# Attention and experts on one core: first weights in two parts, first x by tiles, a 0/1 matrix moved to VectorE

**Profile.** How to read it: one execution, slowest core, us unless ns; L and a number is a source line. 1 busy time by engine, 2 the same in 40 slices (tenths; PEclk the granted TensorE clock), 3 DMA queues, 4 the chain that set the end, 5 groups by cost and what they waited for, 6 DMA issues and landing times.

```text
span 1017.5 us, 20311 instructions
## 1 busy us (share of the span) xinstructions
PE 961.6 (95%) x7200; PEld 770.5 (76%) x7200; DVE 718.2 (71%) x2005; ACT 655.8 (64%) x1904; POOL 339.9 (33%) x333
## 2 busy tenths in 40 slices
PE   3889997789999999999999999999999999998997
PEld 2656775668888878888788887888888778776775
DVE  4888799446776576665766656666566778877885
ACT  3756566887676756676566766677666765665761
POOL 0331122223224234342343423444221434333343
PEclk9999999989999999999999999999999999999999
DMA  6586323451424434554355553546434433433233
GB/s 200 166 307 252 123 99 131 136 191 33 135 85 135 147 110 155 162 176 150 112 154 158 177 160 114 154 146 177 158 113 145 126 115 103 143 84 97 88 100 99
DMA packets 65412, 142.78 MB, mean 140 GB/s; under 512 B 7776, under 2 KB 40288, under 8 KB 63520
## 3 DMA queue, kind: packets, MB, share of 16 engines
q1 hardware_dynamic: 52880, 92.19, 27.9%
q0 software_dynamic: 12432, 49.29, 16.4%
HBM read 104.76 MB, written 36.70 MB: 139 GB/s over the span
## 4 chain that ended last, share of the span: by engine, by line
PE 79%; issue 7%; DVE 7%; ACT 4%; POOL 2%; DMA 1%; SPq 0%; DVEq 0%; POOLq 0%; ACTq 0%
PE PS L662 14%; PE PS L704 13%; PE PS L663 12%; PE PS L664 12%; PE PS L695 12%; PE PS L685 12%; PE PS L812 2%; DVE PS L1242 1%; ACT ohB L890 1%; PE PS L804 1%; DVE acc L1329 1%; DVE acc L995 1%; ACT ohB L894 1%; ACT pp L933 1%; POOL rstd L1347 1%
## 5 line engine op out<-in xcount | busy, mean ns | idle before, releaser
L933 ACT ACTIVATE pp<-PS,nmax 128x128 f32<-128x128 f32 (+3 forms) x512 | 263.1, 531 | 124.7 <-DVE nmax L1242 124.7
L1242 DVE CUSTOM_DVE_ANT_0 PS<-PS,maskw 128x128 f32<-128x128 f32 (+3 forms) x512 | 232.8, 525 | 5.9 <-PE PS L685 5.9
L1398 POOL TENSOR_TENSOR yy<-yf,yy 128x512 fp32r<-128x512 f32 x63 | 83.4, 1323 | 315.4 <-ACT yy L849 315.4
L695 PE MATMUL PS<-ident,pp 128*128 128x128 f32 x1280 | 166.4, 276 | 5.2 <-ACT pt L849 5.2
L685 PE MATMUL PS<-qk 64*128 64x256 f32 (+2 forms) x1536 | 146.4, 335 | 13.5 <-DVE qk L1228 8.4
L695 PEld LDWEIGHTS PS<-ident,pp 128*128 128x128 f32 x1280 | 141.4, 141 | 21.3 <-issue 9.8
L704 PE MATMUL PS<-pt,vv 128*64 128x512 f32 (+3 forms) x1024 | 152.0, 439 | 0.4 <-ACT pp L933 0.4
L704 PEld LDWEIGHTS PS<-pt,vv 128*64 128x64 f32 x1024 | 67.9, 136 | 91.5 <-issue 72.8
L685 PEld LDWEIGHTS PS<-qk 64*128 64x128 f32 x1536 | 113.2, 189 | 30.6 <-issue 10.1
L1248 DVE COPY pt<-PS 128x384 f32<-128x384 f32 (+1 forms) x192 | 113.3, 591 | 13.4 <-PE PS L695 13.3
L933 ACT ACTIVATION_READ_ACCUMULATOR pp<-PS,nmax 128x1 f32 x512 | 107.8, 211 | 0.0
(11 more groups left out here) (169 smaller groups left out, 2094.9 us busy)
## 6 DMA issues: line engine op xcount, KB each, us to landing
rb<-rr_scratch SPq DMA_DIRECT2D x128, 128.0 KB, 3.4
wr<-wm_scratch SPq DMA_DIRECT2D x16, 768.0 KB, 5.5
y_scratch<-acc SPq DMA_DIRECT2D x39, 256.0 KB
acc<-in_x SPq DMA_DIRECT2D x16, 512.0 KB, 5.5
wm_scratch<-hh SPq DMA_DIRECT2D x10, 768.0 KB, 4.0
xs_scratch<-wr SPq DMA_DIRECT2D x7, 1024.0 KB, 5.0
xs<-xs_scratch SPq DMA_DIRECT2D x7, 1024.0 KB, 4.8
xn_scratch<-acc SPq DMA_DIRECT2D x8, 512.0 KB, 3.0
```

Source lines behind the costliest of these rows:

```text
L695: done = e.transpose(o, pp[:, i % 4, P_AT[t] + 128 * kt:P_AT[t] + 128 * kt + 128], ident[:, :])
L933: e.activation(pp[:, b, P_AT[t]:P_AT[t] + n], g[:, at:at + n], ACT.Exp, scale=-1.0, bias=nmax[:, b, t:t + 1], accum_out=rs[:, i % 4, 2 * t ...
L1242: e.tensor_tensor_reduce(o, o, maskw[:, 512 - n:512], -1.0, 3e38, ALU.add, ALU.min, accum_out=nmax[:, b, t:t + 1]).then_inc(v_max, 1)
L1398: e.tensor_tensor(yy[:, i % 2, 1, :], yf[:, :], f32(yy[:, i % 2, 0, :]), ALU.subtract).then_inc(g_yl, 1)
```

**Old kernel.**

| | us |
|---|---|
| median of 3 runs | 1018.9 |
| the runs | 1015.6, 1018.9, 1021.94 |
| the profiled execution | 1019.62 |
| its span, first to last instruction | 1017.5 |
| busy in the span: TensorE, VectorE, ScalarE, GpSimd | 961.6, 718.2, 655.8, 339.9 |
| mean granted clock of TensorE | 0.988 |

**Computes.**

```
xn  = layernorm(x)
q   = xn @ w_q;  lat = xn @ w_kv_down;  k, v = split(lat @ w_kv_up)      # 16 heads of 64
att = softmax(causal(q @ k.T / 8)) @ v @ w_out
s   = sigmoid(xn @ gate_w.T + lb_bias)                                   # 8 experts, best 2 per token
w   = top2 weights of s, normalised
moe = sum over e, for its tokens: silu(xn @ G[e].T) * (xn @ U[e].T) @ D[e].T * mean(w of e)
out = x + att + moe + shared_expert(xn)
```

**Modification.** Weights go in the parts d, kA, qA, vA, qB, kB, vB: A is the first 256 columns (of both halves of q), which serve pairs 0 and 1 (v: heads 0 to 3), B the other 768. kA and qA are split before x is transposed, vA after the first query, the B parts after the second value piece (u = -1.3 to -1.1). x of batch 0 is loaded in four tiles with a semaphore each; statistics and transposes wait tile by tile. Gate weights, mask, bias and `kc` are issued by ScalarE. Gate weights and mask are converted after vA's split. `ohB` is written by two VectorE instructions per step. Transposed probabilities of heads 7 to 21 are all evicted by ScalarE. Some lags and bank estimates change; `split_moe` starts 0.6 units later.

```diff
+WEIGHT_PARTS = ("d", "kA", "qA", "vA", "qB", "kB", "vB")
+BUSY_HEADS = range(7, 22)
-LAG = {"ys": 3, "exp": 3, "pt": 3, "y": 2, "yh": 3, "yl": 8, "q": 1, "k": 3, "sg": 2, "h": 1, "hh": 4, "hl": 9,
-       "bt": 0, "rr": 6, "rb": 9, "max": 1}
+LAG = {"wm": 5, "ys": 7, "exp": 3, "pt": 3, "y": 0, "yh": 4, "yl": 8, "q": 0, "k": 3, "sg": 2, "h": 1, "hh": 4,
+       "hl": 9, "bt": 0, "rr": 6, "rb": 8, "max": 1}
...
-      "scale": -2.2, "rows": -1.6, "first": 54.0, "last": 176.0, "split": -1.3, "experts": 23.0, "shared0": 17.0,
+      "scale": -2.2, "rows": -1.6, "first": 54.0, "last": 176.0, "split": -0.7, "experts": 23.0, "shared0": 17.0,
...
-        "out_part": 1, "down": 2, "recip_rows": 3, "block_rows": 4}
+        "out_part": 1, "down": 2, "recip_rows": 2, "block_rows": 3}
...
-    at(-9.9, "split_w", "k")
-    at(-8.9, "split_w", "v")
+    for u, name in ((-8.5, "vA"), (-1.3, "qB"), (-1.2, "kB"), (-1.1, "vB")):
+        at(u, "split_w", name)
...
     put("norm_scale", 0)
+    put("split_w", "kA")
+    put("split_w", "qA")
     for c in range(2):
         put("norm_rows", 0, c)
         tick()
-    put("split_w", "q0")
-    put("split_w", "q1")
...
+        def on_scalar(i, j):
+            return (i + j) % 2 == 0 or i in BUSY_HEADS
...
         def sync_program(e):
             w = Waits(e)
-            e.dma_start(x_in(0), rows128(x[0])).then_inc(d_xin[0], 16)
+            for t in range(4):
+                e.dma_start(x_in(0)[:, t, :], x[0, 128 * t:128 * t + 128, :]).then_inc(d_x0[t], 16)
             e.dma_start(ident[:, :], consts[:, 0:128]).then_inc(d_ident, 16)
-            e.dma_start(gw[:, :, :], gate_w).then_inc(d_gw, 16)
-            e.dma_start(lb[:, :], lb_bias).then_inc(d_lb, 16)
-            e.dma_start(kc[:, :], consts[:, 384:672]).then_inc(d_kc, 16)
-            e.dma_start(hf[:, 0, :], consts[:, 800:1312]).then_inc(d_mask, 16)
-            for name in ("d", "q0", "q1", "k", "v"):
-                if name == "q0":
-                    w.wait_ge(d_xin[0], 16)
+            for name in WEIGHT_PARTS:
...
-                    w.wait_ge(v_wlo, whi_at["v"])
+                    w.wait_ge(v_wlo, whi_at["vB"])
                 e.dma_start(xr_w, w_moe[SPLIT_ORDER[q]]).then_inc(d_wmraw, 16)
...
-                    w.wait_ge(v_wlo, whi_at["q1"])
+                    w.wait_ge(v_wlo, whi_at["qA" if p < 2 else "qB"])
...
-                    w.wait_ge(v_wlo, whi_at["k"])
+                    w.wait_ge(v_wlo, whi_at["kA" if p < 2 else "kB"])
...
-                    w.wait_ge(v_wlo, whi_at["v"])
+                    w.wait_ge(v_wlo, whi_at["vB" if g4 else "vA"])
...
                     for t in range(4):
+                        w.wait_ge(v_xn, 4 * i + t + 1)
                         done = e.transpose(g[:, t * 128:t * 128 + 128], x_in(i)[:, t, j * 128:j * 128 + 128], ident[:, :])
...
-                    w.wait_ge(v_sel, i + 1)
-                    w.wait_ge(a_sel, i + 1)
+                    w.wait_ge(v_sel, 3 * i + 3)
...
         def scalar_program(e):
             w = Waits(e)
+            e.dma_start(gw[:, :, :], gate_w).then_inc(d_gw, 16)
+            e.dma_start(hf[:, 0, :], consts[:, 800:1312]).then_inc(d_mask, 16)
+            e.dma_start(lb[:, :], lb_bias).then_inc(d_lb, 16)
+            e.dma_start(kc[:, :], consts[:, 384:672]).then_inc(d_kc, 16)
...
-                    for n in range(4 * i, 4 * i + 4):
-                        e.activation(ohB[:, i % 2, n % 4, :], iota[:, 0:2 * NBLK], ACT.Abs, bias=hi[:, n:n + 1],
-                                     scale=-1.0).then_inc(a_abs, 1)
...
-                        last = e.activation(ohB[:, i % 2, n % 4, :], ohB[:, i % 2, n % 4, :], ACT.Relu,
-                                            bias=token[:, n % 32:n % 32 + 1], scale=-float(TOKENS))
...
+                    if i == "vA":
+                        w.wait_ge(d_gw, 16)
+                        e.tensor_copy(gwH[:, :, :], gw[:, :, :]).then_inc(v_cst, 1)
...
+                        e.tensor_copy(maskw[:, :], hf[:, 0, :]).then_inc(v_cst, 1)
...
+                    o, n = ohB[:, i % 2, :, :], 4 * i % 32
+                    e.tensor_tensor(o, iota[:, 0:2 * NBLK].unsqueeze(1).to_broadcast([128, 4, 2 * NBLK]),
+                                    hi[:, 4 * i:4 * i + 4].unsqueeze(2).to_broadcast([128, 4, 2 * NBLK]),
+                                    ALU.is_equal).then_inc(v_sel, 1)
+                    w.wait_ge(v_sel, 3 * i + 2)
+                    e.tensor_tensor(o, o, token[:, n:n + 4].unsqueeze(2).to_broadcast([128, 4, 2 * NBLK]),
+                                    ALU.mult).then_inc(v_sel, 1)
```

More of the change, by code:

```diff
@@ L298, in attention_moe_kernel @@
         part_d = nc.dram_tensor("part_scratch", [TOKENS, C], F32)
+        d_x0 = [new_sem(f"d_x0{i}") for i in range(4)]
         d_xin = [new_sem(f"d_xin{i}") for i in range(2)]
         d_ident, d_mask, d_gw, d_lb, d_kc = (new_sem("d_" + n) for n in ("ident", "mask", "gw", "lb", "kc"))
-        d_wraw = {n: new_sem("d_wraw_" + n) for n in ("d", "q0", "q1", "k", "v")}
+        d_wraw = {n: new_sem("d_wraw_" + n) for n in WEIGHT_PARTS}
         d_wout = new_sem("d_wout")
@@ L363, in attention_moe_kernel @@
                     fixed[NBATCH - 1, piece[2] // 2] = added[piece]
-        whi_at = {n: i + 1 for i, n in enumerate(("d", "q0", "q1", "k", "v"))}
+        whi_at = {n: i + 1 for i, n in enumerate(WEIGHT_PARTS)}
         group_of = {k: item[-1] for k, item in enumerate(items)}
@@ L435, in attention_moe_kernel @@
         xr_w = xr[:, :, :].rearrange("p a n -> p (a n)")[:, 0:768]
[L436 to L442, removed]
+        raw_k, raw_q = acc[:, 0, :, :].rearrange("p t n -> p (t n)"), pp[:, 2:4, 0:1024]
+        raw_v, q_in = xr[:, :, :].rearrange("p a n -> p (a n)"), w_q.rearrange("p (c n) -> p c n", c=2)
+        raw_w = {"d": (rb[:, 0:256], w_kvd) + tuple(a[:, :, :].rearrange("p c n -> p (c n)") for a in (wdH, wdL))}
+        for part, n in (("A", slice(0, 256)), ("B", slice(256, 1024))):
+            raw_w["k" + part] = raw_k[:, n], w_kvu[:, n], wkH[:, n], wkL[:, n]
+            raw_w["q" + part] = raw_q[:, :, n], q_in[:, :, n], wqH[:, :, n], wqL[:, :, n]
+            raw_w["v" + part] = raw_v[:, n], w_kvu[:, 1024 + n.start:1024 + n.stop], wvH[:, n], wvL[:, n]
         rank, steps, below, jc, pcol, iota, token = (kc[:, i:j] for i, j in (
@@ L478, in xs_ready, with x_loaded @@
             return (v_xtl, 2) if b < 1 else (d_xs, 16 * b)
+        def x_loaded(b, t):
+            return (d_xin[b % 2], 16 * ((b + 1) // 2)) if b else (d_x0[t], 16)
         def scaled(b):
@@ L508, in exps @@
             return 8 * P + (1 + 2 * h, 2 + 2 * h, 5 + h, 7 + h)[t]
+        def on_scalar(i, j):
+            return (i + j) % 2 == 0 or i in BUSY_HEADS
         def pt_evictor(i, j):
-            n = sum((a + b) % 2 == (i + j) % 2 for a in range(i + 1) for b in range(3 if a < i else j + 1))
-            return (i + j) % 2 == 0, n
+            n = sum(on_scalar(a, b) == on_scalar(i, j) for a in range(i + 1) for b in range(3 if a < i else j + 1))
+            return on_scalar(i, j), n
         def pt_done(i, j):
-            on_scalar, n = pt_evictor(i, j)
-            return (a_pt if on_scalar else v_pt), n
+            scalar, n = pt_evictor(i, j)
+            return (a_pt if scalar else v_pt), n
         def pt_part(i, j):
@@ L578, in sync_program @@
                     moe_load(0)
-                elif kind == "split_moe" and lag == 8:
+                elif kind == "split_moe" and lag == LAG["wm"] + 3:
                     s = i % 2
@@ L858, in scalar_program @@
                     copy(out_w(i)[1], acc[:, 0, :, :].rearrange("p t n -> p (t n)")).then_inc(a_wo, 1)
-                elif kind == "split_moe" and lag == 5:
+                elif kind == "split_moe" and lag == LAG["wm"]:
                     s = i % 2
@@ L882, in scalar_program @@
                     e.activation(rv("s"), lgf, ACT.Exp, scale=-1.0).then_inc(a_sig, 1)
[L883 to L888, removed]
-                    for n in range(4 * i, 4 * i + 4):
-                        e.activation(ohB[:, i % 2, n % 4, :], iota[:, 0:2 * NBLK], ACT.Abs, bias=hi[:, n:n + 1],
-                                     scale=-1.0).then_inc(a_abs, 1)
-                    for n in range(4 * i, 4 * i + 4):
-                        w.wait_ge(a_abs, n + 1)
-                        last = e.activation(ohB[:, i % 2, n % 4, :], ohB[:, i % 2, n % 4, :], ACT.Relu,
-                                            bias=token[:, n % 32:n % 32 + 1], scale=-float(TOKENS))
-                    last.then_inc(a_sel, 1)
                 elif kind == "latent" and lag == 0:
@@ L1351, in gpsimd_program @@
                                     ALU.subtract).then_inc(g_wo, 1)
-                elif kind == "split_moe" and lag == 6:
+                elif kind == "split_moe" and lag == LAG["wm"] + 1:
                     s = i % 2
```

20 lines of the change are left out of this document (8 added, 12 removed).

**Predicted.** TensorE was taken to bound the kernel (busy 95%), with open time before 241 us, where DVE, then ACT, bound stages 2 and 3. Sum: 1019.6 - 0.3 - 3.0 - 10.5 = 1005.8 us, range 997 to 1016.

**After the run.** Faster: a run takes 0.9% less time than it did.

| | before | after |
|---|---|---|
| median of 15 runs each | 1019.03 | 1009.39 |
| lowest and highest | 1015.54, 1022.34 | 1006.88, 1016.68 |
| the profiled execution | 1019.62 | 1010.27 |
| its span | 1017.5 | 1008.5 |

The ratio is 0.991, interval 0.9893 to 0.9927. The prediction was 1005.8 (997 to 1016). The median lies in the range, 3.6 us above the forecast, but the sum's terms did not each come out; the stages tell it.

The account below looks back on a forecast made before the run.

Parts of the forecast that it names:

- The start: Up to the second scores: first scores 5.0 us earlier, then given back behind three splits; -0.3 us, bounds -5.0 and +2.
- start kept: Rival at the start: the key's low part isn't held up by the splits, giving -5.0 us, 1001.1 us in all; chance 0.10.
- From there to 122 us: From the second scores to 122 us: same work in nearly the same order, 0 us, bounds -3 and +3.
- Evictions of heads 7 to 21 to ACT: Stage 2 (122.06 to 172.17 us, DVE the bound): moving evictions relieves DVE, -3.0 us, bounds 0 and -6.8.
- The 0/1 matrix: Stage 3 (172.17 to 240.74 us, ACT the bound): work moves to DVE, stage 58 us, -10.5 us, bounds 0 and -16.3.
- The collision: Rival in stage 3: wide instructions wait for GpSimd, 6.3 us on DVE; gain only -4.2, 1012.1 us; chance 0.18.
- The rule weighed in the forecast: For the wide instructions: DVE instructions with two SBUF inputs and GpSimd ones reading SBUF hold a shared read port exclusively.
- Lags and bank estimates: PE-bound middle: cost nothing; rival, banks promised too early, 0.35 us in each of 64 pairs, 1028 us, chance 0.09.
- PE-bound again: Rival: DVE's token waits vanish, stage 3 near 53.5 us (-15), stage 2 gives -5; 999.3 us, chance 0.13.

Follow-up runs that it names:

- E1: The changed kernel with the splits qB, kB, vB moved behind the low part of pair 1's key on VectorE: 1008.23 us, ratio 0.991.
- E2: The changed kernel with qB and kB split while TensorE makes the latent, v's parts while it makes the query: 1004.43 us, ratio 0.9879.
- E5: The changed kernel with the 0/1 matrix (ohB) written by ScalarE again, evictions of heads 7 to 21 still on ScalarE: 1022.46 us, ratio 1.0044.
- E8: The changed kernel with ohB on ScalarE and alternating evictions as before, only the start and lags staying changed: 1020.92 us, ratio 1.0038.
- E3: The changed kernel with evictions of heads 7 to 21 alternating between ScalarE and VectorE again: 1019.12 us, ratio 1.0006.
- E10: The kernel before with only the evictions of heads 7 to 21 put on ScalarE: 1019.34 us, ratio 1.0008.
- W: The part of the change that writes ohB by two wide VectorE instructions per step; alone in the kernel before: 1015.64 us, ratio 0.9968.
- E6: The kernel before with only ohB's two wide VectorE instructions put in: 1015.64 us, ratio 0.9968.
- E: The part of the change that puts all evictions of heads 7 to 21 on ScalarE; alone in the kernel before: 1019.34 us, ratio 1.0008.
- E4: The changed kernel with the lags and bank estimates of the kernel before: 1010.49 us, ratio 0.9921.
- S: The rest of the change, start and lags, without wide instructions and evictions on ScalarE; alone: 1020.92 us, ratio 1.0038 against the kernel before.
- E7: The changed kernel with the low part of the ten expert weights made by VectorE in place of GpSimd: 1009.16 us, ratio 0.9909.

**Why the prediction was right or wrong.**

- **The start: the second scores right in place and mechanism, the first 0.8 us late.** First scores 20.82 (20.0 said), second 34.27 (34.4), exps 37.44 (37.5). The scaling of x began at 8.08, not 7.6: it still waited 0.95 us for GpSimd's part of the statistics, where the forecast let it wait for d's low part alone. PE still waited 0.94 us for v's low part, which the forecast had put at nothing. The rival "start kept" fell. In E1 its condition held, the key was not held up by the splits, and the time stayed, because the second exps wait for the load behind vB, a step of the forecast's own chain. E2 shows what keeps the 5 us.
- **From there to 122 us: 0 said, +1.0 measured from the second scores on.** It is the sum of three stretches: -1.02 us up to the third pair's scores, +1.06 in the next, +0.98 in the one from 70.54 on; from 91 us on both kernels take the same. The forecast's bound named the second ("the later splits push it up"), in another form. GpSimd's split of an output weight at 49.72 (2.39 us) and the expert's at 52.08 (1.85), delayed by the start, now run one after the other beside DVE's third scaling, which takes 4.13 us (2.65 before). PE waits 2.70 us behind it (1.35 before), and then its clock stands at the lower level for a while (last section). PE's idle time in this stretch is the same, 3.69 against 3.70; its busy time is 16.89 against 15.82. In the stretch from 70.54 on PE waited 1.8 us for DVE (1.2 before), and its granted clock is 0.92. Before:

```profile
70.16:89.85 19.69, 17.45 (x124) 12.21 (x124) 17.19 (x55) 10.88 (x30) 5.57 (x8) 1.00 0.75 257
```

After:

```profile
70.54:91.22 20.68, 18.92 (x126) 13.35 (x126) 17.39 (x55) 11.04 (x30) 6.12 (x8) 0.92 0.74 247
```

In E5, with the same code there and a wait of 1.6 us, the clock is 1.00 and the stretch takes 19.79 us. So this part does not come with the change each time.
- **"Evictions of heads 7 to 21 to ACT ... -3.0 us": this step failed.** Stage 2 came out at +0.5, outside its bounds of 0 and -6.8. The count was right: nine evictions, 5.30 us, left DVE. But the term took DVE's other instructions as fixed. By groups of stage 2, six sums of 128x256 went from 2.54 to 4.57 us, the 39-element one from 0.28 to 1.77, one of 64 from 0.20 to 1.27, one of 8 from 1.22 to 0.17. Between kernels in which the 39-element instruction took about the same, the evictions give -1.97 (E5 against E8) and -1.94 (after against E3); alone, in E10, they give -1.1. So the term itself was too large by a third to two thirds. It had no working behind it but PE's idle 6.84 us. In E10 DVE is busy 2.96 us less, but idle 1.9 us more, waiting for PE and ACT, so that about a third of the relief reached the stage.
- **"The 0/1 matrix ... -10.5": right in sum, partly by luck.** Stage 3 is 57.57 (58 said). Alone, W gives -3.65 (E6), and the rest needs E, whose gain the forecast had booked as a term of stage 2 only, though its 48.7 us for DVE already counted it. Two errors of size cancel: DVE is 53.9 us busy, not 48.7, and it is 94% full, not 84%. That 58 came out so closely is luck.
- **The collision: its price was right, its effect was not.** 22.6 - 15.3 = 7.3 us against 6.3 estimated, and yet no -4.2 in place of -10.5, since DVE could be filled further than the rival assumed. The rule weighed in the forecast (the Trainium skill, page "SBUF — State Buffer", section "Who interferes with whom") is borne out for the wide instructions too: 0.48 us alone, up to 2.11 beside GpSimd.
- **Lags and bank estimates: right**, 0 as far as 0.25% tells (E4). **PE-bound again:** not reached; PE is 53.8 of 57.6 us busy in stage 3.
- **S, the start and the lags: -0.3 us said, about +3.8 measured.** In each of three pairs of kernels that differ by S alone the ratio is higher by 0.0036 to 0.0038 with it: E8 against none, E3 against E6, E5 against E10. That is about as much as the 3.6 us by which the median missed the forecast, and no term of the sum held it. The mean granted clock of the runs is lower with S each time: 0.985 against 0.989, 0.983 against 0.989, 0.980 against 0.987. The profile of E8 spreads the time over the stages (+0.6 at the second scores, +0.9 in stage 2, +1.4 in stage 3), differences of a size that one profile hardly tells. Which of its edits it is, no run separates; E4 speaks against the lags alone. E and W without S would, by these pairs, come to a ratio of about 0.987, an estimate.

**What to carry to other kernels.**

Before pricing work that moves between two engines, ask of each stage which engine is the bound after the other edits: here one and the same move cost 1.3 us beside one bound and gave 6.4 beside the other, so parts of a change are to be summed per stage and engine, not per edit. When work is moved off one wait, follow the in-order queues to the next one: in E1 the key was free, and the exps still waited for a load behind the last split. Look first for time in which the engines wait anyway (E2). Where a chain of short VectorE instructions sets a stage's end, a few us of what is saved there hang on where GpSimd's pieces happen to fall, so give such a term a bound on the wrong side too.

**What the runs showed of the hardware that was not expected.**

**Very short instructions last until GpSimd's has ended.** 39 elements: 0.18 us in E5, E7 and E8, 0.28 before, 1.77 in after beside a GpSimd subtraction of 1.80. In the nine of twelve profiles in which a GpSimd instruction ran when it began, it ended 0.03 to 0.05 us after that one. 64 elements: 0.20 to 1.27 beside one of 1.29. These have one tensor as input, and so has the scaling that the forecast set beside the two-input rule; that rule does not cover them. The same page and section of the Trainium skill counts such scalar operations (`tensor_scalar`) among those that can enter a mode that takes the shared ports, and says that the later of the two then waits for the whole of the other. The traces agree in both instances, with starts 0.07 and 0.08 us behind GpSimd's.

**Behind a longer wait PE's clock was lower as well.** Cut finer, behind the three waits for DVE that grew, after:

```profile
56.00:58.00 2.00, 1.52 (x6) 0.48 (x5) 2.00 (x9) 1.97 (x9) 0.00 (x0) 0.50 0.97 241
...
157.45:160.00 2.55, 2.55 (x20) 2.46 (x22) 2.52 (x11) 0.01 (x1) 0.00 (x0) 0.57 0.98 282
...
173.99:177.00 3.01, 3.01 (x24) 2.39 (x24) 2.98 (x13) 0.74 (x4) 0.00 (x0) 0.65 0.97 301
```

and in the same places before:

```profile
56.00:58.00 2.00, 1.77 (x8) 0.97 (x9) 2.00 (x7) 2.00 (x10) 0.00 (x0) 1.00 0.77 200
...
157.61:160.00 2.39, 2.39 (x26) 1.99 (x27) 2.36 (x8) 0.00 (x0) 0.00 (x0) 1.00 0.96 275
...
172.17:175.00 2.83, 2.42 (x25) 1.89 (x26) 2.83 (x12) 2.83 (x10) 0.52 (x1) 1.00 0.29 93
```

Ahead of them PE had waited for DVE 2.70, 2.77 and 3.66 us after, and 1.35, 1.94 and 1.68 before. In the first case the granted clock fell to the lower level (0.50, and means between the two levels in the others), in the second it stayed at the higher one. The forecast priced a wait by its own length; in the stretch from 49.96 the 1.06 us of loss stand in PE's busy time (+1.07), none in its idle time. What the longer wait would have cost at the higher clock, no run separates.
